# Spreading a residual's operations over more steps, an earlier flag and register load, and a later eviction

### What does this kernel compute?

```python
def reference(x, ...):                       # x: 16 x 512 x 128, f32
    x = x + layernorm(attn(layernorm(x)))    # 16 heads of 8, rotary q and k, causal softmax, then proj
    x = x + layernorm(ffn(layernorm(x)))
    return x

def ffn(x):                                  # hidden size 512, ternary weights, one scale for each output
    h = silu(tlin(x, w1)) * tlin(x, w2)
    h = gelu(tlin(h, h1))
    h = gelu(tlin(h, h2))
    return tlin(h, w3)
```

### Which lines change?

The four operations of batch 0's residual on GpSimd, which stood together in step 76, are put at steps 76 (the inverse root), 77 (subtract the mean), 80 (multiply) and 83 (add). The flag's product on TensorE moves from step 84 to 82, and with it what VectorE makes of it, two steps later, from 86 to 84. TensorE's wait for the flag and its register load stand ahead of step 89 in place of after step 90; the branch stays where it was. ScalarE evicts the turned maxima after the exponential of their own step instead of after that of the step ahead, while all other side evictions stay one step ahead.

```diff
 ON0_STEP, PROJ0_STEP, Y0_STEPS, XT0_STEP = 66, 71, (74, 75, 76), 95
+X1_STEPS = 77, 80, 83
-FLAG_STEP = 84
+FLAG_STEP, READ_STEP = 82, 89
...
                 if s == Y0_STEPS[2]:
                     inverse_root("y0")
+                if s == X1_STEPS[0]:
                     pool.wait_ge(ln_rstd, NORMS.index("y0") + 1)
                     nc.gpsimd.tensor_tensor(y[:], y[:], meanvar[:, :, 0:1].to_broadcast([P, TILES, D]),
                                             ALU.subtract).then_inc(y0_step, 1)
+                if s == X1_STEPS[1]:
                     pool.wait_ge(y0_step, 2)
                     nc.gpsimd.tensor_tensor(y[:], y[:], rstd[:].unsqueeze(2).to_broadcast([P, TILES, D]),
                                             ALU.mult).then_inc(y0_step, 1)
+                if s == X1_STEPS[2]:
                     pool.wait_ge(y0_step, 3)
                     nc.gpsimd.tensor_tensor(x_sb[:, 0], y[:], x_sb[:, 0], ALU.add).then_inc(x1_ready, 1)
...
-            for s in range(MAIN_STEPS):
+            for s in range(READ_STEP):
                 step(s)
             pe.wait_ge(flag_made, 1)
             for n in range(W_PIECES):
                 pe.wait_ge(w_hi_in[n], 16)
             has_low = pe.value_load(flag[0:1, 0:1], min_val=0, max_val=1)
+            for s in range(READ_STEP, MAIN_STEPS):
+                step(s)
             with pe.If(has_low == 0):
...
-                ahead = range(s + (LEAVE_AHEAD if s > EXP_LAG else 0), s + LEAVE_AHEAD + 1)
-                return [name for a in ahead for name in SIDE.get(a, ())]
+                early = [name for name in SIDE.get(s + 1, ()) if name[0] != "m"]
+                if s == EXP_LAG:
+                    early = list(SIDE.get(s, ())) + early
+                return [name for name in SIDE.get(s, ()) if name[0] == "m"] + early
```

### Where does the old version spend its time?

The page is one execution under the profiler, slowest core; times in us unless marked ns, Lnnn a source line. Parts: engine busy times, 40 slices in busy tenths (PEclk is TensorE's granted clock), DMA queues, the critical chain, the costliest instruction groups (busy, mean ns, idle before and its releaser), DMA issues.

```text
span 158.6 us, 2829 instructions; the slowest of 8 cores (156.7 to 158.6 us)
## 1 busy us (share of the span) xinstructions
PE 144.4 (91%) x898; PEld 100.0 (63%) x898; DVE 122.5 (77%) x457; ACT 111.7 (70%) x228; POOL 72.5 (46%) x95
## 2 busy tenths in 40 slices
PE   7999897999999999999999979999999989999910
PEld 5767556857666576664855635655688767788910
DVE  6598979799997979978679695497397659368781
ACT  3349697788879888988986767665642998855700
POOL 7556879979422141320548616157453530302020
PEclk9999999699999999999999999999999999999985
DMA  4897000635705751240200000000000000000102
GB/s 136 230 350 256 4 0 11 145 96 183 250 3 186 244 200 53 66 182 4 66 4 0 4 0 0 0 4 0 0 0 0 0 0 0 4 2 0 66 4 70
DMA packets 6258, 11.20 MB, mean 71 GB/s; under 512 B 993, under 2 KB 4321, under 8 KB 6242
## 3 DMA queue, kind: packets, MB, share of 16 engines
q1 hardware_dynamic: 5954, 10.66, 21.5%
q10 hardware_dynamic: 288, 0.33, 0.6%
HBM read 3.78 MB, written 0.52 MB: 27 GB/s over the span
## 4 chain that ended last, share of the span: by engine, by line
PE 57%; DVE 18%; ACT 10%; issue 8%; POOL 5%; POOLq 1%; DVEq 0%
PE banks L706 10%; PE banks L746 9%; PE banks L723 9%; PE banks L778 7%; DVE banks L1325 7%; PE banks L779 7%; PE banks L615 4%; PE banks L609 3%; DVE work L1382 2%; DVE work L1379 2%; DVE qrows_all L1387 1%; POOL rstd L442 1%; ACT work L1055 1%; ACT krows_all L1051 1%; PE banks L953 1%
## 5 line engine op out<-in xcount | busy, mean ns | idle before, releaser
L1325 DVE CUSTOM_DVE_ANT_0 banks<-banks,later 128x128 f32<-128x128 f32 (+3 forms) x128 | 59.2, 518 | 9.7 <-PE banks L706 9.6
L996 ACT ACTIVATE probs<-banks 128x512 f32<-128x512 f32 (+1 forms) x88 | 45.3, 561 | 5.5 <-PE banks L723 5.0
L706 PE MATMUL banks<-alone_all,qT_all 128*128 128x512 f32 (+1 forms) x88 | 39.7, 457 | 1.7 <-DVE rowmax L1325 1.5
L564 POOL TENSOR_SCALAR_AFFINE_SELECT probs<-probs 128x512 f32<-128x512 f32 x32 | 20.1, 635 | 37.5 <-ACT probs L996 37.5
L723 PE MATMUL banks<-qT_exp,alone_all 128*128 128x128 f32 (+3 forms) x128 | 34.8, 330 | 1.5 <-issue 0.7
L706 PEld LDWEIGHTS banks<-alone_all,qT_all 128*128 128x128 f32 x88 | 16.9, 193 | 18.8 <-DVE rowmax L1325 13.5
L723 PEld LDWEIGHTS banks<-qT_exp,alone_all 128*128 128x128 f32 x128 | 22.8, 195 | 4.7 <-issue 1.9
L746 PE MATMUL banks<-probs,v_sb 128*32 128x128 f32 (+3 forms) x256 | 22.2, 441 | 0.7 <-DVE o_tok L1353 0.4
L1325 DVE DVE_READ_ACCUMULATOR2_ANT rowmax<- 128x1 f32 x128 | 17.9, 140 | 0.0
L779 PE MATMUL banks<-alone_all,w_hi 128*128 128x512 f32 (+1 forms) x48 | 16.4, 357 | 0.0
L442 POOL TENSOR_TENSOR rstd<-veps,neg_half 128x4 f32<-128x4 f32 x6 | 6.5, 1075 | 21.8 <-DVE veps L1247 21.8
(11 more groups left out here) (170 smaller groups left out, 266.1 us busy)
## 6 DMA issues: line engine op xcount, KB each, us to landing
ffn_f<-ffn_w SPq DMA_DIRECT2D x4, 704.0 KB, 6.1
w_hi<-ffn_f SPq DMA_DIRECT2D x4, 704.0 KB, 3.5
alone_all<-kT_flat SPq DMA_DIRECT2D x24, 64.0 KB, 2.0
v_sb<-later SPq DMA_DIRECT2D x1, 1152.0 KB, 9.8
alone_all<-later SPq DMA_DIRECT2D x1, 1024.0 KB, 7.1
out<-x_sb SPq DMA_DIRECT2D x4, 128.0 KB, 1.9
x_sb<-x SPq DMA_DIRECT2D x1, 256.0 KB, 4.5
xn<-qkv_w ACTq DMA_DIRECT2D x1, 192.0 KB, 3.4
```

Of the source, the lines that this page charges most:

```text
L564: nc.gpsimd.affine_select(out=diag, in_=diag, compare_op=ALU.is_ge, fill=0.0, base=0, pattern=[[0, PER], [1, P]], channel_multiplier=-1).t ...
L706: nc.tensor.matmul(banks[:, BANK_S + n % SRING, 0:len(heads) * nk], qT_max[:, u % 2, qt * P:nk], kT[:, u % KRING, heads[0]:heads[-1] + 1, ...
L996: nc.scalar.activation(probs[:, kt, heads[0]:heads[-1] + 1, 0:nq], banks[:, BANK_E + n % ERING, 0:len(heads) * nq].rearrange("p (h n) -> p ...
L1325: last = nc.vector.tensor_tensor_reduce(score, score, later[:, (TILES - 1 - qt) * P:], 1.0, MASKED, ALU.add, ALU.max, rowmax[:, b, qt, hea ...
```

### How fast was the old version?

| | before |
|---|---|
| device time, median of 3 (us) | 161.9 (161.41 to 162.36) |
| device time of the profiled execution (us) | 160.39 |
| span of its slowest core (us) | 158.6 |
| TensorE matmul, busy | 144.4 us (91%) |
| VectorE, busy | 122.5 us (77%) |
| ScalarE, busy | 111.7 us (70%) |
| GpSimd, busy | 72.5 us (46%) |
| chain that ended last, by engine | PE 57%, DVE 18%, ACT 10%, issue 8%, POOL 5% |

### What happened to the run time?

Change in run time: +0.5%.

| | before | after |
|---|---|---|
| device time, median of 20 runs each (us) | 161.88 (160.46 to 163.11) | 162.53 (161.52 to 165.23) |
| device time of the profiled execution (us) | 160.39 | 163.05 |
| span of its slowest core (us) | 158.6 | 161.3 |
| TensorE matmul, busy | 144.4 us | 146.5 us |
| VectorE, busy | 122.5 us | 122.5 us |

The changed kernel is slower: ratio 1.005, 95% interval 1.0028 to 1.0072. The ratios here leave out executions in which one half of the chip ran disturbed.

What follows compares the result with a forecast made beforehand. TensorE was taken to bound most of the attention, with GpSimd and ScalarE on the chain between 83 and 100 us. Gains of 0.5 + 0.3 + 0.3 = 1.1 us gave 161.9 - 1.1 = 160.8 us, range 159.7 to 162.1.

Steps and rivals of the forecast that it cites:

- The residual, 0.5 us: Unit 5's last tile: selection runs right behind its exponential, product with v waits only for TensorE; gain 0.5 us.
- The register load, 0.3 us: TensorE behind step 90: 0.74 us of issue shrinks with the load moved ahead of step 89; gain 0.3 us.
- The eviction, 0.3 us: ScalarE's idle time ahead of evictions is filled by one exponential; gain 0.3 us at the last unit, none in the middle.
- The feed-forward part starts that much earlier: After attention: all gains, 1.1 us in sum, lie ahead of the feed-forward part and bring its start forward.
- the second step: The register load moved from behind step 90 to ahead of step 89, counted as 0.3 us gained.
- The loss that it named: Load empties TensorE's queue at step 89 (0.74 us), later evictions delay first scores (0.8 us): 162.9 us; chance of slower 0.09.

### Why was the prediction wrong?

The prediction said 160.8 us, 1.1 us faster; the kernel was slower, 162.53 against 161.88 us, ratio 1.005 (1.0028 to 1.0072). The main cause: with the register load gone from behind step 90, TensorE reaches the transposes of batch 0's normalised rows before VectorE has them. It stands idle for 1.41 us, and in all 8 cores of the profiled execution its granted clock then fell to about 0.5 for the work that starts the feed-forward part. The first feed-forward activation came 1.25 us later (76.8 to 76.9 us after the first eviction of turned maxima, against 75.5 to 75.6). With ten products of zeros in that wait, the clock stayed at 1.00 in all 8 cores and the same stretch took 75.5 us, as in the kernel before: by this stretch, the fall of the clock is what made the kernel slower (the device time with the wait filled, 0.9935 to 1.0184 of the kernel before, decides nothing). That it was not faster either is due to VectorE's rows: with GpSimd's selections held back until they were written, the stretch took 74.5 us.

- **The residual, 0.5 us: right.** The selection was to start right behind its exponential and the product with v was to wait for nothing. Both happened, and with the spread residual alone the stretch was 0.4 to 0.5 us shorter in the two cores whose clock had not fallen.
- **The register load, 0.3 us: the step that failed.** The prediction said that the 0.74 us of issue behind step 90 would shrink because the load moved to where TensorE waits in any case. The gap did go, and ahead of step 89 only 0.17 us of issue appeared. But TensorE's time was counted as the kernel's time, without asking which wait comes next. The gap had kept TensorE in step with VectorE: in core 3 of the kernel before, the normalised rows ended at 94.99 + 1.53 = 96.52 us and TensorE took them up 0.15 us later, at 96.67 us, with no idle time. The same 0.15 us lies between rows and transposes where TensorE does wait (96.46 and 96.61 us in the changed kernel), so it is the handover, and there was no slack in this core; in four others the transposes came 0.31 to 0.34 us behind the rows, a slack of less than 0.2 us. Nearly all that TensorE gained beyond VectorE's gain could only become idle time there. With the flag's product and the load moved alone the kernel took 163.16 us, ratio 1.007 (1.0031 to 1.0109); with these alone put back, the stretch took 75.0 us, 0.5 to 0.6 us less than before, with no wait.
- **Its size was too low as well.** The work on both sides of the gap overlaps when the gap is gone: in core 3 the score behind step 90 started 1.25 us after the transposes ahead of it (92.59 and 93.84 us), and 0.33 us after them in the changed kernel (91.89 and 92.22 us). With the flag's product and the load moved alone, TensorE was 1.15 us ahead behind that place, not 0.3.
- **What a faster engine triggers: not in the prediction.** With TensorE ahead, exponentials are ready sooner, and GpSimd's selections (it zeroes the diagonal blocks of the exponentials) fall in a row on VectorE's four normalising operations: 1.8 us of selections beside them in place of 0.76, and 2.18 us in place of 1.53. With the selections held back until the rows were written, the four took 1.11 us and the kernel 160.29 us, ratio 0.9933 (0.987 to 0.9996). The Trainium skill (SBUF — State Buffer, section "SBUF: two separate sides") says that a VectorE operation in a two-port mode or with two inputs in SBUF shares a pair of ports with GpSimd, and that the one which gets the pair holds it for its whole instruction while the other is blocked. The trace agrees in its timing: an operation of 0.34 us took up to 0.765 us beside a selection of 0.63 us and ended 0.08 us behind it, and three of the four did so. In core 0 of the kernel before, a selection that began 0.13 us behind such an operation took 0.71 us itself. No run shows in which mode these VectorE operations ran.
- **The eviction, 0.3 us: mis-sized.** It was to fill ScalarE's idle time and delay nothing. It delayed nothing, but alone it made the stretch only 0.1 us shorter; TensorE's gap of 0.74 us behind step 90 was still there.
- **"The feed-forward part starts that much earlier": fell with the second step.** Up to its wait TensorE was about 1.55 us ahead in core 3: it started its last score ahead of the transposes at 94.75 us, 70.31 us after the first eviction, where the kernel before started it at 96.39 us, 71.86 us after it. More than the forecast 1.1 us was there, and was spent waiting; the fall of the clock then made the stretch 1.25 us longer than before.
- **The loss that it named was another one.** It feared that the load would empty TensorE's queue and that the later evictions would hold up each unit's first scores. Neither shows: 0.17 us of issue ahead of step 89, and with the later eviction alone the eight evictions spanned 68.52 to 68.61 us, against 68.62 to 68.65 before.

The clock was not in the prediction at all. The Trainium skill (TensorE: Matmul & The Clock Gate, section "What's actually happening") says that TensorE's clock is halved by default and is released by activity. The trace agrees: 1.00 with the wait filled, 0.5 behind the empty one.

What stays open: the same 1.41 us of waiting let the clock fall in 8 of 8 cores of the changed kernel, but in 5 of 8 with the flag's product and the load moved alone, where the difference between cores was 1.2 to 1.4 us. So the wait doesn't decide alone whether the clock falls. How often it does shows in the mean granted clock of all 8 cores over 20 executions of each: 0.975 in the changed kernel, 0.981 in the kernel before. In the profiled execution of the kernel with only the flag's product and the load moved, cores that kept the clock throughout had 0.990 and cores that lost it only here 0.977. By these numbers, an estimate, about half of the cores of the changed kernel lose the clock here in an execution, which fits a median that moved by 0.65 us where the stretch grew by 1.25. With the residual spread alone the clock fell in 2 of 8 cores, some 3 us earlier, right behind the gap that follows step 90; no run tells why there and not in the kernel before, which has the same gap. It also wasn't tried to move the transposes one step later, behind a product with v that would fill the wait with useful work.

### What carries over to other kernels?

Before a gain on a pipelined engine is counted, find its next wait for another engine and how much slack is there: here it was 0 to 0.2 us, and what went beyond it became idle time. A gap that looks like waste can be what keeps two engines in step; taking it away can put GpSimd's and VectorE's work side by side and leave TensorE idle, and its clock can fall behind that, which cost 1.2 to 1.4 us here, more than removing the gap had given (1.15 us). One added wait, on an engine with slack, turned this change from 0.5% slower to about 0.7% faster (interval 0.04% to 1.3%).

### What did the runs show of the hardware?

- An idle stretch of 1.41 us, in a TensorE that in core 3 had been busy for 14.51 of the 15 us from 75 to 90 us at a granted clock of 1.00, was followed by a granted clock of about 0.5 in 8 of 8 cores of one kernel and 5 of 8 of another. Behind a wait of 0.28 to 0.35 us at the same place the clock stayed at 1.00 in all 8 cores.
- With 1.27 us of products of zeros put into that wait, the clock stayed at 1.00 in all 8 cores.
- Four VectorE operations of 128x128 f32 took 1.11 us alone, 1.53 us beside 0.76 us of GpSimd selections and 2.18 us beside 1.8 us of them. Each that took over 0.6 us ended 0.08 us behind a selection. A selection that began ahead of a VectorE operation, or up to 0.07 us behind its start, took 0.63 to 0.65 us; those that began 0.09 to 0.14 us behind it took 0.71 to 0.75 us themselves.
- A register load on TensorE cost 0.17 us of issue ahead of the next matmul at step 89. With load and branch together behind step 90 the gap was 0.74 us, and the matmuls on both sides of it started 1.25 us apart, where they start 0.33 us apart without it.
